# The tail of a transformer block with 16 experts: scatter-adds two to a wave, rows of shared tokens summed on chip

### What is the reference?

```python
# x: [8, 512, 256] (8 batches of 512 tokens, 4096 tokens in all)
h = layernorm(x) * (1 + ca) + sa
x = x + ga * attention(h)                 # 16 heads, latent q and kv, causal
h = layernorm(x) * (1 + cb) + sb
x = x + gb * ffn(h)

def ffn(h):                               # all 4096 tokens as one list, T = 4096
    scores = softmax(h @ gate_w.T)        # 16 experts
    topk_w, topk_i = top_k(scores, 4); topk_w /= topk_w.sum(-1)
    # each expert has 128 seats, filled in order of the tokens; what comes later is dropped
    buf[e, seat] = token; wbuf[e, seat] = weight; empty seats: token T, weight 0
    xg = h[buf]                           # 16 x 128 rows of 256
    mid = silu(xg @ w_gate[e]) * (xg @ w_up[e])      # 176 wide
    eout = (mid @ w_down[e]) * wbuf
    y = zeros.at[buf].add(eout)           # a token can be in up to four experts
    return y + silu(h @ sw_gate) * (h @ sw_up) @ sw_down
```

### Which lines change?

- Scatter-adds: two to a wave. The two of a wave don't wait for each other; a wave waits until the one before it has landed (`added`, 32 for a wave). A token that both experts of a pair hold would be added twice at once, so the row of the odd expert is added on chip to that of the even one: `same` is a 128 x 128 matrix for each pair (1 where the seats hold the same token), made once ahead of the experts (`turn_tokens` on TensorE, `same_tokens` on VectorE); `merge` multiplies it with the odd expert's rows and `merge_out` adds the product to the even one's. The odd expert's rows that were merged get an index past the end and are skipped.
- Result buffers: eight in place of four.
- Gathers: eight go ahead, and those of experts 8 to 15 are issued two at a time ahead of waves 0 to 3.
- Seats of the last batch: a one-hot for each token's choice (four to a token) in place of one for each of the 16 experts, a quarter of the elements; the parts are spread over the experts by a multiplication with the one-hot of the choices, and TensorE sums all 16 products in one accumulation of 96 columns.
- The inner row is cut into 88 and 88 in place of 128 and 48; its two transposes go to one bank and are copied out by one instruction.

```diff
--- before.py
+++ after.py
@@ -32,7 +32,7 @@
 FW = QL + KL + DR
 NPAIR = NH // 2
 NE, TOPK, IM, IS, CAP = 16, 4, 176, 352, 128
-IR = IM - P
+IR = IM // 2
 MT = [(0, 128), (128, 128), (256, 96)]
 LN_EPS, RMS_EPS = 1e-5, 1e-6
 SCALE = 1.0 / float(np.sqrt(DN + DR))
@@ -203,9 +203,11 @@
         iota_s = sb("iota_s", [P, P], I32)
         seat = sb("seat", [P, P])
         taken = sb("taken", [P, NT, NE])
-        value = sb("value", [P, NT, NE, 2])
-        rest = sb("rest", [P, NT, NE, 2])
-        parts = sb("parts", [P, NT, NE, 2, 3], BF16)
+        chosen = sb("chosen", [P, NT * TOPK, NE])
+        seatk = sb("seatk", [P, NT * TOPK])
+        value = sb("value", [P, NT * TOPK, 2])
+        rest = sb("rest", [P, NT * TOPK, 2])
+        parts = sb("parts", [P, NT * TOPK, 2, 3], BF16)
         placed = sb("placed", [P, NE, 2])
         slotf = sb("slotf", [P, NT * TOPK])
         slot = sb("slot", [P, NT * TOPK], U32)
@@ -215,12 +217,18 @@
         tab = sb("tab", [P, NE, 2])
         toku = sb("toku", [P, NE], U32)
 
-        onehot = [t.rearrange("p (e s) -> p e s", s=P) for t in (qn[:].rearrange("p t n -> p (t n)").bitcast(BF16),
-                                                                 qtok[:].rearrange("p t n -> p (t n)").bitcast(BF16))]
+        onehot = qn[:].rearrange("p t n -> p (t n)").bitcast(BF16).rearrange("p (k s) -> p k s", s=P)
+        spread_parts = qtok[:].rearrange("p t n -> p (t n)").bitcast(BF16)[:, 0:NT * TOPK * NE * 6].rearrange(
+            "p (k e c) -> p k e c", e=NE, c=6)
+        same = qn[:].rearrange("p t n -> p (t n)").rearrange("p (k s) -> p k s", s=P)
+        matched = sb("matched", [P, NE // 2])
+        dest = sb("dest", [P, NE // 2])
+        destu = sb("destu", [P, NE // 2], U32)
         xg = [t[:].rearrange("p a n -> p (a n)")[:, k * 2 * H:(k + 1) * 2 * H] for t in (x_in, h1, hT, x1) for k in range(2)]
-        ey = [x_res[:, i, :] for i in range(NT)]
+        ey = [t[:, i, :] for t in (x_res, tmp) for i in range(NT)]
+        RY = len(ey)
         RX = len(xg)
-        ROWS_AHEAD = 6
+        ROWS_AHEAD = 8
         xgT = sb("xgT", [P, 2, 2, P])
         eth = sb("eth", [P, IM])
         emid = sb("emid", [P, 2, IM])
...
@@ -567,17 +579,25 @@
             for e in range(ROWS_AHEAD):
                 if e == 4:
                     shared(LAST)
+                if e == 6:
+                    pool.wait_ge(base_ready, B + 1)
                 gather_rows(e)
+
+            def scatter_add(e, index):
+
+                pool.indirect_dma_start(outr, bass.IndirectOffsetOnAxis(ap=index, axis=0), ey[e % RY], None,
+                                        bounds_check=T - 1, oob_is_err=False, compute_op=ALU.add).then_inc(added, 16)
+
             pool.wait_ge(base_out, B * 16 + 16)
-            for e in range(NE):
-                pool.wait_ge(ey_ready, e + 1)
-                if e:
-                    pool.wait_ge(added, 16 * e)
-                pool.indirect_dma_start(outr, bass.IndirectOffsetOnAxis(ap=toku[:, e:e + 1], axis=0),
-                                        ey[e % NT], None, bounds_check=T - 1, oob_is_err=False,
-                                        compute_op=ALU.add).then_inc(added, 16)
-                if e + ROWS_AHEAD < NE:
-                    gather_rows(e + ROWS_AHEAD)
+            for k in range(NE // 2):
+                for e in (2 * k + ROWS_AHEAD, 2 * k + 1 + ROWS_AHEAD):
+                    if e < NE:
+                        gather_rows(e)
+                pool.wait_ge(merged_ready, k + 1)
+                if k:
+                    pool.wait_ge(added, 32 * k)
+                scatter_add(2 * k + 1, destu[:, k:k + 1])
+                scatter_add(2 * k, toku[:, 2 * k:2 * k + 1])
 
         @block.tensor
         def _(pe):
@@ -748,11 +768,19 @@
                 pe.wait_ge(parts_ready, 1)
                 for t in range(NT):
                     pe.wait_ge(onehot_ready, t + 1)
-                    for e in range(NE):
-                        col = 6 * (t * NE + e)
-                        mm = pe.matmul(PS[:, 2, col:col + 6], onehot[t % 2][:, e, :],
-                                       parts[:, t, e, :, :].rearrange("p c k -> p (c k)"), start=True, stop=True)
-                    mm.then_inc(placed_ps, 1)
+                    for k in range(t * TOPK, (t + 1) * TOPK):
+                        mm = pe.matmul(PS[:, 2, 0:6 * NE], onehot[:, k, :],
+                                       spread_parts[:, k, :, :].rearrange("p e c -> p (e c)"),
+                                       start=k == 0, stop=k == NT * TOPK - 1)
+                mm.then_inc(placed_ps, 1)
+
+            def turn_tokens():
+
+                pe.wait_ge(tok_ready, 1)
+                for k in range(NE // 2):
+                    mm = pe.transpose(PS[:, 6 + k // 4, bass.ts(k % 4, P)],
+                                      tab[:, 2 * k, 0:1].to_broadcast([P, P]), ident[:])
+                mm.then_inc(token_ps, 1)
 
             def turn_h1(n, c, bank):
                 pe.wait_ge(h1_ready, n + 1)
@@ -935,18 +963,30 @@
             def turn_inner(e):
                 q = e % 2
                 pe.wait_ge(emid_ready, e + 1)
-                pe.transpose(PS[:, 4 + q, 0:P], emid[:, q, 0:P], ident[:])
-                pe.transpose(PS[0:IR, 4 + q, P:2 * P], emid[:, q, P:IM], ident[:]).then_inc(emT_ps, 1)
+                if e:
+                    pe.wait_ge(emT_ready, e)
+                pe.transpose(PS[0:IR, 4, 0:P], emid[:, q, 0:IR], ident[:])
+                pe.transpose(PS[0:IR, 4, P:2 * P], emid[:, q, IR:IM], ident[:]).then_inc(emT_ps, 1)
 
             def down(e):
                 r, q = e % RE, e % 2
                 pe.wait_ge(emT_ready, e + 1)
                 if e >= 2:
                     pe.wait_ge(ey_ready, e - 1)
-                pe.matmul(PS[:, 6 + q, 0:H], emT[:, q, 0, :], ew_d(r, 0, P), start=True, stop=False)
+                else:
+                    pe.wait_ge(same_ready, 1)
+                pe.matmul(PS[:, 6 + q, 0:H], emT[0:IR, q, 0, :], ew_d(r, 0, IR), start=True, stop=False)
                 pe.matmul(PS[:, 6 + q, 0:H], emT[0:IR, q, 1, :], ew_d(r, 1, IR), start=False,
                           stop=True).then_inc(ey_ps, 1)
 
+            def merge(k):
+                pe.wait_ge(ey_ready, 2 * k + 2)
+                if k:
+                    pe.wait_ge(merged_ready, k)
+                pe.matmul(PS[:, 5, 0:H], same[:, k, :], ey[(2 * k + 1) % RY],
+                          start=True, stop=True).then_inc(merge_ps, 1)
+
+            turn_tokens()
             turn_rows(0)
             for e in range(NE):
                 gate_up(e)
@@ -954,11 +994,15 @@
                     turn_inner(e - 1)
                 if e + 1 < NE:
                     turn_rows(e + 1)
+                if e >= 4 and e % 2 == 0:
+                    merge(e // 2 - 2)
                 if e >= 2:
                     down(e - 2)
             turn_inner(NE - 1)
             down(NE - 2)
+            merge(NE // 2 - 2)
             down(NE - 1)
+            merge(NE // 2 - 1)
 
         @block.scalar
         def _(act):
@@ -1134,8 +1178,8 @@
                               egate[e].rearrange("(c p) n -> p c n", p=P)).then_inc(ew_landed[r], 16)
                 act.dma_start(ering[r][:, 0:4 * IM].rearrange("p (c n) -> p c n", c=2)[:, :, IM:2 * IM],
                               eup[e].rearrange("(c p) n -> p c n", p=P)).then_inc(ew_landed[r], 16)
-                act.dma_start(ew_d(r, 0, P), edown[e, 0:P, :]).then_inc(ew_landed[r], 16)
-                act.dma_start(ew_d(r, 1, IR), edown[e, P:IM, :]).then_inc(ew_landed[r], 16)
+                for k in range(2):
+                    act.dma_start(ew_d(r, k, IR), edown[e, k * IR:(k + 1) * IR, :]).then_inc(ew_landed[r], 16)
 
             for e in range(RE):
                 load(e)
@@ -1147,8 +1191,8 @@
 
             def inner_out(e):
                 act.wait_ge(emT_ps, e + 1)
-                act.activation(emT[:, e % 2, 0, :], PS[:, 4 + e % 2, 0:P], ACT.Copy)
-                act.activation(emT[0:IR, e % 2, 1, :], PS[0:IR, 4 + e % 2, P:2 * P], ACT.Copy).then_inc(emT_ready, 1)
+                act.activation(emT[0:IR, e % 2, :, :].rearrange("p c s -> p (c s)"), PS[0:IR, 4, 0:2 * P],
+                               ACT.Copy).then_inc(emT_ready, 1)
 
             rows_out(0)
             for e in range(NE):
@@ -1317,24 +1361,31 @@
 
                 dve.wait_ge(before_ready, 2 * LAST)
                 top_sums()
-                ch.link(dve.tensor_copy(value[:, :, :, 0], over_e(tid[:])))
-                ch.step(dve.tensor_tensor(value[:, :, :, 1], score[:], over_e(tsum[:]), ALU.mult))
-                ch.step(dve.tensor_copy(parts[:, :, :, :, 0], value[:]))
-                ch.step(dve.tensor_tensor(rest[:], value[:], parts[:, :, :, :, 0], ALU.subtract))
-                ch.step(dve.tensor_copy(parts[:, :, :, :, 1], rest[:]))
```

(66 more changed lines are left out.)

### What did one profiled run look like?

One profiled execution on the slowest core, in us unless ns is written; L12 is line 12 of the kernel. 1 busy time (PEld: TensorE's weight loads), 2 busy tenths in 40 slices (PEclk: granted clock), 3 DMA queues, 4 the chain that ended last, 5 costly groups with the idle time before them and its releaser, 6 DMA issues.

```text
span 1253.1 us, 26074 instructions
## 1 busy us (share of the span) xinstructions
PE 1177.9 (94%) x7620; PEld 953.2 (76%) x7620; DVE 836.0 (67%) x2581; ACT 667.2 (53%) x1920; POOL 276.5 (22%) x332
## 2 busy tenths in 40 slices
PE   6799999999999999999999999999999999996782
PEld 3688778887888778887888778877888778873441
DVE  3677568776777667775877677766877577756221
ACT  2476626663567536763576447663667356731220
POOL 1000122211221122113212131212221122102553
PEclk9999999999999999999999999999999999997977
DMA  9410001000200001000100001000100010004752
GB/s 304 142 57 0 1 18 51 0 0 0 67 0 0 0 17 50 0 0 11 56 0 0 0 17 50 0 0 17 50 0 0 0 50 1 0 1 136 210 129 38
DMA packets 48317, 46.17 MB, mean 37 GB/s; under 512 B 10048, under 2 KB 44960, under 8 KB 48296
## 3 DMA queue, kind: packets, MB, share of 16 engines
q1 hardware_dynamic: 29096, 30.90, 8.1%
q0 software_dynamic: 7168, 6.37, 2.8%
q10 hardware_dynamic: 12032, 8.65, 2.4%
HBM read 35.04 MB, written 15.11 MB: 40 GB/s over the span
## 4 chain that ended last, share of the span: by engine, by line
PE 84%; DMA 5%; DVE 4%; issue 2%; ACT 2%; SPq 1%; POOL 1%; POOLq 0%; DVEq 0%; ACTq 0%
PE PS L671 11%; PE PS L692 10%; PE PS L802 8%; PE PS L650 7%; PE PS L651 6%; PE PS L652 6%; DMA out<-x_res,toku 5%; PE PS L636 4%; PE PS L810 4%; PE PS L831 3%; PE PS L623 3%; PE PS L626 2%; PE PS L627 2%; PE PS L624 2%; PE PS L625 2%; PE PS L781 2%
## 5 line engine op out<-in xcount | busy, mean ns | idle before, releaser
L987 ACT ACTIVATE probs<-probs,nmax 128x512 f32<-128x512 f32 (+3 forms) x512 | 283.0, 554 | 124.5 <-DVE nmax L1231 121.5
L1231 DVE CUSTOM_DVE_ANT_0 probs<-PS,cmask 128x512 f32<-128x512 f32 (+3 forms) x512 | 229.3, 488 | 98.6 <-PE PS L652 96.2
L540 POOL DMA_INDIRECT tab_dram<-entry,slot x112 | 110.5, 986 | 392.4 <-PE PS L692 371.1
L650 PE MATMUL PS<-kTh,qTh 128*128 128x512 f32 (+3 forms) x512 | 177.5, 347 | 1.7 <-DVE qTl L1262 1.5
L651 PE MATMUL PS<-kTl,qTh 128*128 128x512 f32 (+3 forms) x512 | 164.9, 322 | 0.0
L652 PE MATMUL PS<-kTh,qTl 128*128 128x512 f32 (+3 forms) x512 | 164.9, 322 | 0.0
L996 ACT ACTIVATE pT<-PS 128x384 f32<-128x384 f32 (+3 forms) x320 | 127.3, 462 | 70.6 <-PE PS L671 70.5
L671 PE MATMUL PS<-ident,probs 128*128 128x128 f32 x1280 | 164.8, 275 | 0.0
L692 PE MATMUL PS<-pT,kmat 128*64 128x512 f32 (+3 forms) x1024 | 151.9, 439 | 0.3 <-issue 0.3
L671 PEld LDWEIGHTS PS<-ident,probs 128*128 128x128 f32 x1280 | 141.4, 140 | 10.3 <-issue 7.4
L692 PEld LDWEIGHTS PS<-pT,kmat 128*64 128x64 f32 x1024 | 68.0, 136 | 76.0 <-issue 62.1
(11 more groups left out here) (242 smaller groups left out, 2084.9 us busy)
## 6 DMA issues: line engine op xcount, KB each, us to landing
x_in<-in_x SPq DMA_DIRECT2D x8, 512.0 KB, 5.9
modb<-mod_dram SPq DMA_DIRECT2D x8, 512.0 KB, 5.4
h_dram<-mod_dram SPq DMA_DIRECT2D x1, 4096.0 KB
h_dram<-h SPq DMA_DIRECT2D x8, 512.0 KB, 3.0
out<-base SPq DMA_DIRECT2D x8, 512.0 KB
pT<-in_wo SPq DMA_DIRECT2D x1, 2048.0 KB, 10.6
tab_dram<-entry,slot POOLq DMA_INDIRECT x112
oT<-in_wqnT SPq DMA_DIRECT2D x1, 1536.0 KB, 11.2
```

What stands on the lines that cost most here:

```text
L540: pool.indirect_dma_start(tab_dram[:, :], bass.IndirectOffsetOnAxis(ap=slot[:, j:j + 1], axis=0), entry[:, j, :], None, bounds_check=NE * ...
L650: pe.matmul(PS[:, bank, 0:n], qTh[:, h, rows_q], kTh[:, 0:n], start=True, stop=False)
L987: act.activation(probs[:, UO[u]:UO[u] + UW[u]], probs[:, UO[u]:UO[u] + UW[u]], ACT.Exp, scale=-1.0, bias=nmax[:, u:u + 1], accum_out=psums ...
L1231: dve.tensor_tensor_reduce(out=probs[:, UO[u]:UO[u] + UW[u]], in0=PS[:, SBANK[u], 0:UW[u]], in1=cmask[:, S - UW[u]:S], scale=-1.0, scalar= ...
```

### How fast was the old version?

| | |
|---|---|
| time, median of 3 runs | 1249.4 us (1245.29 to 1251.21) |
| the profiled execution: its own time, its span | 1254.99 us, 1253.1 us |
| TensorE busy over the span | 1177.9 us (94%) |
| VectorE, ScalarE, GpSimd busy | 67%, 53%, 22% |
| mean granted TensorE clock | 0.978 |
| scatter-adds on the chain that ended last | 16, from 1172.98 us on |
| in the last 23 us, 1230 to 1253: TensorE busy, its granted clock | 1.94 us, 0.61 |

### What did the forecast say?

The prediction took a serial chain of scatter-adds, each waiting for the one before to land, as the tail's bound. Waves give 22 us less, minus 2.5 (later start) and 3 (DMA load): 16.5 us less, 1233 us, range 1226 to 1242.

### Faster or slower?

New time over old: 0.9844, so faster.

The kernel after takes 1230.62 us (median of 4; the three that the ratio rests on lie between 1230.3 and 1230.73 us, one execution took 2365.81 us and is left out of it), the kernel before 1250.12 us. The ratio is 0.9844, with a 95% interval of 0.9818 to 0.9869: 19.5 us less. The profiled execution of after took 1230.5 us; that of before took 1254.99 us, more than any of its four timed ones (1245.29 to 1251.21 us).

The account below looks back on a forecast made before the run.

Parts of the forecast that it names:

- sum for the end of the kernel: Tail: 22 us less from the waves, less 2.5 for the later start and 3 for stretched early waves: 16.5 us less.
- the chain before: Scatter-adds of the kernel before: fifteen periods of 4.67 us, the last landing 3.81 us after its start, 74 us in all.
- The price of a wave: Two scatter-adds: the second starts 1.9 us later, lands 3.8 us after that, restart 0.85 us: 6.6 us a wave.
- Load on the DMA engines: Early waves: two scatter-adds, gathers and weights together stretch them by 3 us in all.
- The front: Up to the first scatter-add: it starts near 1175.5 us, 2.5 us later than before.
- the shorter placing of seats: Ahead of the scatter-adds: four comparisons shrink to a quarter, 6.6 us less; spreading costs 1.7 us; some 5 us remain.
- turning and comparing the token rows: Ahead of the first expert: eight token rows turned and compared, delaying it by 1.5 to 2 us.
- the first wave waits for later experts and a merge: Before the first scatter-add: wait for expert 4's gate and up (11.45 us after the first transpose) and a merge, about 3 us more.
- The rival, TensorE as the new bound: Expert tail: if the granted clock stays at half, two experts take 12 us or more, about 1256 us; slower 0.03.

### Why was the forecast right, and which terms of it were off?

**The main cause.** The tail was a chain of 16 scatter-adds, each waiting for the landing of the one before it; the kernel after waits for 8 landings. From the first to the last scatter-add that is 51.1 us in place of 74.8. With one wait added, which puts the second of each pair behind the landing of the first and leaves everything else of the change in place, it is 74.3 us again and the kernel takes 1251.0 us (1250.1 before, 1230.6 after). The forecast, 1233 us by fewer landings, named this cause and its range of 1226 to 1242 us holds the time. Its sum for the end of the kernel, 16.5 us less, was too small by 5.7 us against the two profiled executions (22.2 us from the last attention output on): 4.6 us by the chain before and 1.1 us by the part ahead of the first scatter-add, both below.

**The price of a wave: right.** It said 6.6 us: 1.9 us of issue for the second, 3.8 us to its landing, 0.85 us to restart. The waves with no weight loads beside them took 6.45 to 6.67 us. With four to a wave, on output rows of their own, they took 10.27 and 10.08 us, by the same terms 10.3. The Trainium skill, DMA: Bandwidth & Descriptors, section on the anatomy of one DMA, puts a DMA from GpSimd at 2.0 us for setup and completion plus its bytes over 436 GB/s, and most of the 2 us at the write's confirmation; for 128 KB that would be an estimate of 2.3 us for the whole. This case's trace agrees for the part behind the issue only: 3.87 us from start to landing less 1.56 us of issue is 2.3 us. The whole took 3.87 us, and the measurement decides.

**The chain before: mis-sized.** It took the scatter-add at 1243.10 us for the sixteenth, and so fifteen periods of 4.67 us. That is the fifteenth; the last starts at 1247.75 us, and the mean of the fifteen periods is 4.98 us. The unloaded ones are 4.65 us; three took 6.0 to 6.2 us. From first start to last landing it was 78.6 us and not 74, so that the waves had 4.6 us more to give than forecast. The error is one of reading: the chain of waits shows the landing at 1243.10 us as its last transfer, and the last scatter-add's own landing isn't in it. Counting the starts in GpSimd's timeline would have shown it. The period of 4.67 us was 70.1 us over fifteen, so it comes from the same misreading; that it lies at the 4.65 us of an unloaded period, and the restart of 0.85 us at the 0.83 us measured, was luck.

**Load on the DMA engines: right in size.** It allowed 3 us for the early waves, put down to scatter-adds, gathers and weight loads together and not worked out from a number, so that the size is in part luck. The first two took 8.35 and 8.03 us, 3.3 us over two of 6.55. Without the weight loads of experts 8 to 15 (the output is then wrong) they took 6.66 and 6.60 us, with the gathers in place, so it is the loads; the kernel took 1225.0 us. The Trainium skill, DMA: Bandwidth & Descriptors, section Issuing engines are not separate DMA queues, says that transfers started by ScalarE and GpSimd run on the same DMA engines. The traces agree: with ScalarE's loads beside it, the time from a wave's second scatter-add to the next wave was 6.4 and 6.1 us, and 4.6 to 4.7 us without them.

**The front (up to the first scatter-add): the sum was pessimistic by about 1 us, and its parts hid a wait.** It said 5 us less by the shorter placing of seats, 1.5 to 2 us more for turning and comparing the token rows, and some 6 us more since the first wave waits for later experts and a merge; 2.5 us later in all. Measured against the last attention output it is 1.4 us later: 4.4 us less by the seats, 0.9 us more by the turning, and 4.9 us more from the first expert's rows to the first scatter-add (14.8 and not 9.9 us). The seats alone, in the kernel before, move the first scatter-add by only 1.2 us and the time by nothing that can be told (ratio 0.9994, 0.998 to 1.0008), though VectorE's work is 4.4 us shorter. ScalarE, an engine that no term of the forecast had, issues 32 weight loads in a row up to 46.5 us after the last attention output starts, and TensorE waits 2.3 us for its first copy out of PSUM; within the first two experts' matmuls behind that wait its granted clock falls to 0.50. In the kernel after, the turning of the token rows fills that wait: there the old seats cost 4.4 us of front, and leaving out the whole merge, with output rows that can't meet, gives nothing (1230.3 us; the 1.1 us that the first scatter-add then starts sooner behind the second expert's result are lost by that result coming 1.0 us later). So each of the two parts changes what the other is worth, and neither can be priced alone.

**The rival, TensorE as the new bound: did not come about.** It needed the granted clock to fall as it did after 1190 us before. From 1172 to 1205 us it was 1.00, and TensorE had work in 31.7 of the 33 us. The first six merges follow one another at 5.4 to 6.2 us (6.3 for two experts and their merge by the forecast), less than any wave took, so only the first wave waited for its experts. The second wave's merge was done 3.0 us before the wave started, the fourth's 5.6 us and the fifth's 6.9 us. The fourth wave starts 0.40 us behind its second gather; the profile puts that wait down to a merge, but to one on `x_res`, which is the fifth pair's, and the fourth pair's, on `tmp`, had ended at 1189.62 us:

```profile
1189.20 0.42 DVE L1629 TENSOR_TENSOR tmp<-PS,tmp 128x256 f32<-128x256 f32 x1
...
1193.77 1.06 POOL L575 DMA_INDIRECT x<-h_dram,toku  x1 [0.30 <-issue]
...
1194.58 0.42 DVE L1629 TENSOR_TENSOR x_res<-PS,x_res 128x256 f32<-128x256 f32 x1
...
1195.23 1.62 POOL L588 DMA_INDIRECT out<-tmp,destu  x1 [0.40 <-DVE x_res L1629]
```

The margin in pace is small all the same: 6.2 us for the first pairs against 6.6 us for an unloaded wave.

**What stays open.** The profiled execution of before was 4.9 us above its median; in it three periods were 1.4 to 1.5 us longer than the unloaded ones. How many of these the faster executions had isn't shown. So it stays open how the 19.5 us between the medians divide; the 22.2 us of the profiles hold for these two executions. Nor is it shown why one execution of the kernel after took 2365.81 us.

### What carries over to other kernels?

- Where a chain of dependent DMAs sets the end, price one link as issue, landing and restart (here 1.6, 2.3 and 0.8 us, and 1.9 us for each further one in the same wave) and count the links by their starts; put as many into one wait as data allows. What keeps two apart, here rows that both would add to, can be resolved on chip: here the merge cost nothing that could be measured, since TensorE would have waited at that place. The Trainium skill, DMA: Bandwidth & Descriptors, section Two DMAs through the same engine are not ordered, says why the pair may not share a row: a second read-modify-write can read what the first has not yet written. No run here lets two share one.
- Before a shorter engine path is counted as a gain, look at what each other engine of the next step is doing at that time, its queue of DMA issues included.

### What did the runs show of the hardware that was not expected?

- A DMA issue on ScalarE's queue takes 0.4 to 0.5 us, and its next copy stands behind it: 32 issues kept it for 15 us, and that was a bound as soon as VectorE's part became shorter.
- GpSimd takes 1.55 to 1.64 us for a scatter-add of 128 rows of 1 KB and 1.0 to 1.1 us for a gather of 128 rows of 2 KB (1.23 us for the first), each with 0.3 us behind it. Two of each make 6.6 us, just a wave: without the late weight loads the first three waves took 6.60 to 6.66 us, and GpSimd's issue and not the landing set them.
- Scatter-adds in flight together don't slow each other: with no weight loads and no gathers beside them, the time from the last issue's start to the next wave was 4.5 to 4.7 us with one, two or four in flight.
- No saving can be seen from rows that are skipped by their index: the waves whose merged rows are left out took 6.45 to 6.67 us, those that write all their rows 6.42 to 6.85 us. Few rows are skipped, though: GpSimd's DMA queue moved 6.20 MB against 6.37, by an estimate some 170 rows of 1 KB, about 20 of the 128 of each second expert.
